# A decoder with experts on one core: written-out batches, two moved steps, and an expert stage without its own preparation block

**Profile.** One profiled execution on the slowest core, in us unless ns is written; L12 is line 12 of the kernel. 1 busy time (PEld: TensorE's weight loads), 2 busy tenths in 40 slices (PEclk: granted clock), 3 DMA queues, 4 the chain that ended last, 5 costly groups with the idle time before them and its releaser, 6 DMA issues. The chain is left out here.

```text
span 1902.1 us, 33234 instructions
## 1 busy us (share of the span) xinstructions
PE 1574.2 (83%) x10671; PEld 1007.5 (53%) x10700; DVE 1171.8 (62%) x2890; ACT 805.3 (42%) x1600; POOL 562.6 (30%) x647
## 2 busy tenths in 40 slices
PE   4699797977998979699989796998878808999995
PEld 3243486443435854434368534443764407888884
DVE  6776455547754654488456546873445456878775
ACT  3266443332665334246653351566333443333331
POOL 4111055110112451001124410011240044777775
PEclk9799998987999989789999897999988958999997
DMA  6532114222512052243121422430214242434343
GB/s 202 93 50 64 33 28 147 70 76 39 68 45 45 16 156 65 76 56 46 46 50 35 153 48 74 64 57 24 37 35 145 100 91 46 68 62 65 62 64 50
DMA packets 111909, 130.84 MB, mean 69 GB/s; under 512 B 39654, under 2 KB 92798, under 8 KB 110230
## 3 DMA queue, kind: packets, MB, share of 16 engines
q1 hardware_dynamic: 86726, 80.35, 19.3%
q0 software_dynamic: 25040, 48.67, 11.7%
HBM read 81.45 MB, written 45.61 MB: 67 GB/s over the span
## 5 line engine op out<-in xcount | busy, mean ns | idle before, releaser
L1033 ACT ACTIVATE probs<-psa 128x512 f32<-128x512 f32 (+3 forms) x928 | 427.7, 516 | 396.2 <-PE psa L1387 237.5
L1174 DVE TENSOR_REDUCE negp<-psd 128x1 f32<-128x512 f32 (+3 forms) x768 | 384.3, 552 | 127.1 <-PE psd L1378 95.8
L1376 PE MATMUL psd<-ks,qs 96*128 96x512 bf16 (+3 forms) x768 | 267.4, 362 | 38.6 <-PEq L412 17.7
L1384 PE MATMUL psa<-qs,ks 98*128 98x512 bf16 (+3 forms) x768 | 251.8, 342 | 18.2 <-DMA qs<-mrow 12.3
L1323 PE MATMUL psv<-probs,v 128*32 128x512 f32 (+4 forms) x2048 | 236.2, 536 | 0.0
L852 POOL CAST mpiece<-negp 128x16 bf16<-128x16 f32 (+1 forms) x48 | 9.6, 200 | 614.7 <-DVE negp L1159 339.3
L1376 PEld LDWEIGHTS psd<-ks,qs 96*128 96x128 bf16 x768 | 76.9, 100 | 211.2 <-DVE negp L1174 136.2
L1179 DVE TENSOR_REDUCE negp<-psd 128x2 f32<-128x308 f32 x256 | 112.9, 474 | 84.2 <-PE psd L1488 82.4
L1796 POOL DMA_INDIRECT out<-y_out,table x72 | 115.2, 1600 | 69.4 <-DVE t L1865 51.4
L1384 PEld LDWEIGHTS psa<-qs,ks 98*128 98x128 bf16 x768 | 75.8, 100 | 90.3 <-ACT probs L1033 35.9
L1378 PE MATMUL psd<-hide_q,identb 128*128 128x128 bf16 x512 | 120.3, 238 | 0.0
(11 more groups left out here) (286 smaller groups left out, 3767.8 us busy)
## 6 DMA issues: line engine op xcount, KB each, us to landing
qs<-xq_pieces SPq DMA_DIRECT2D x192, 64.0 KB, 3.0
ks<-qk_pieces SPq DMA_DIRECT2D x78, 128.0 KB, 4.2
qs<-qk_pieces SPq DMA_DIRECT2D x156, 64.0 KB, 5.4
qk_pieces<-piece POOLq DMA_DIRECT2D x24, 384.0 KB, 3.9
w_raw<-w SPq DMA_DIRECT2D x16, 512.0 KB, 5.1
xq_pieces<-piece POOLq DMA_DIRECT2D x16, 384.0 KB, 3.2
y<-x SPq DMA_DIRECT2D x4, 1024.0 KB, 5.6
xr<-x SPq DMA_DIRECT2D x4, 1024.0 KB, 5.7
```

What stands on the lines that cost most here:

```text
L1033: nc.scalar.activation(probs[:, n % PR, off:], psa[:, n % NA, off:], ACT.Exp, scale=D ** -0.5).then_inc(exp_done, 1)
L1174: nc.vector.tensor_reduce(negp[:, slot_, a // CH, at:at + 1], psd[:, u % ND, 0:b - a], AX.X, ALU.max, negate=True).then_inc(d_free, 1)
L1376: last = nc.tensor.matmul(bank[:, 0:bnd - a], qs[0:KS, i // TPC, h, i % TPC * P:(i % TPC + 1) * P], ks[0:KS, h, a:bnd], start=True, stop=n ...
L1384: last = nc.tensor.matmul(bank[:, off:], ks[0:KSM, h, j * P:(j + 1) * P], qs[0:KSM, c, h, off:], start=True, stop=not diag)
```

**Timings so far.**

| what | value |
|---|---|
| median of 3 runs | 1905.14 us (1901.35 to 1908.61) |
| profiled execution, its own time | 1903.83 us |
| its span in the trace | 1902.1 us |
| PE busy | 1574.2 us, 83% |
| DVE busy | 1171.8 us, 62% |
| ACT busy | 805.3 us, 42% |
| POOL busy | 562.6 us, 30% |
| mean granted TensorE clock | 0.901 |

**Task.**

```python
x = x + attn_block(layernorm(x))          # 16 heads, causal; inside: + attention(layernorm), + mlp(layernorm)
x = x + xattn(ctx, layernorm(x), ctx)     # softmax(q @ k.T / 4) @ v over 154 context rows, masked; @ Wo.T
x = x + ffn(layernorm(x))
# ffn
ew, ei = top_k(xt @ gate_w, 2); ew = softmax(ew)
h = gelu(einsum('td,edf->etf', xt, w1) + b1)
o = einsum('etf,efd->etd', h, w2) + b2
y = layernorm(xt + o) * ln_g + ln_b
out = einsum('et,etd->td', wE, y)         # wE: weight of the token's two experts, else 0
```

**Patch.** The loop over batches becomes a Python loop, so that four batches stand one behind the other in the program. Inside a batch, the two products of context values move behind the transposes of `y2`, one to each chunk; the transposes of `y3`'s first chunk go ahead of the down-projection of the second chunk's first pair, and VectorE writes the scaled `y3` between the fourth and the fifth hidden tile. In `moe` the preparation's programs are called at the head of the main block's programs, so that the barrier between goes. Each engine waits for the tables with a semaphore, SP waits for the scatters before it fetches, and VectorE's splitting of the expert weights is put in another order: it starts once a memset behind the scatters has run, and its last four pieces come behind the first two token tiles.

```diff
@@ middle
-    own = [(("mlp", 1, 0), 1), (("y3T", 0), KC), (("mlp", 1, 1), 1), (("xq", 0), KC)]
+    own = [(("y3T", 0), KC), (("mlp", 1, 0), 1), (("mlp", 1, 1), 1), (("xq", 0), KC)]
@@ stages
-    ... [("ctx", 2 * KC)] + chunks("y2T", KC) + [(("mlp", 0), TPC // 2)] + middle(more)
+    ... [("ctx", KC)]
+            + [(("y2T", 0), KC), (("ctx_v", 0), 1), (("y2T", 1), KC), (("ctx_v", 1), 1)] + [(("mlp", 0), TPC // 2)] + middle(more)
@@ VectorE, in a batch
                 low_parts(dve, FIRST["y2T", 0], group("y2T", 0), actT, 0)
+                context_values(0)
                 norm_scale(dve, NORMS["y2", 1], res, tok, 1)
                 hidden_low(0)
                 low_parts(dve, FIRST["y2T", 1], group("y2T", 1), actT, 1)
+                context_values(1)
...
-                hidden_low(1)
+                hidden_low(1, range(FC // 2))
                 norm_scale(dve, NORMS["y3", 0], res, tok, 0)
+                hidden_low(1, range(FC // 2, FC))
...
+                low_parts(dve, FIRST["y3T", 0], group("y3T", 0), actT, 0)
                 add_pair(dve, FIRST["mlp", 1, 0], 1, 0)
-                low_parts(dve, FIRST["y3T", 0], group("y3T", 0), actT, 0)
@@ TensorE, in a batch (the products of context values leave the place ahead of y2T)
                 for c in range(NCH):
                     pe.wait_ge(ln_done, NORMS["y2", c] + 1)
                     turn(pe, FIRST["y2T", c], tok, c)
+                    context_values(c)
...
+                pe.wait_ge(ln_done, NORMS["y3", 0] + 1)
+                turn(pe, FIRST["y3T", 0], tok, 0)
                 pe.wait_ge(hidT_ready, NCH * FC)
                 down_pair(FIRST["mlp", 1, 0], 0)
-                pe.wait_ge(ln_done, NORMS["y3", 0] + 1)
-                turn(pe, FIRST["y3T", 0], tok, 0)
                 down_pair(FIRST["mlp", 1, 1], 1)
@@ build
-    with nc.Fori(0, B - 1) as b:
-        batch(b, True)
-    batch(B - 1, False)
+    for b in range(B):
+        batch(b, b < B - 1)
@@ moe
+        if n >= E:
+            dve.wait_ge(raw_hi, n - E + 1)              # in low_of_expert
...
-    with nc.Block() as block:                           # the preparation's block
+    def prepare_sync(sp): ...                           # its programs, now functions
+    def prepare_gpsimd(pool): ...
+    def prepare_scalar(act): ...
+    def prepare_vector(dve): ...
...
             scatter(range(NT))
-            pool.sem_inc(slots_sent, 1)
-            pool.wait_ge(slots_out, (B + 1) * SCATTERS * 16)
+        nc.gpsimd.memset(sent[:], 0.0).then_inc(slots_sent, 1)
...
             dve.wait_ge(slots_sent, 1)
-            for n in LOWS_FIRST:
+        for n in range(E + E // 2):
                 low_of_expert(dve, n)
-
-    nc.all_engine_barrier(sems_to_clear=range(min(s.num for s in pre), max(s.num for s in pre) + 1))
...
         @block.sync
         def _(sp):
+            prepare_sync(sp)
...
+            sp.wait_ge(slots_out, (B + 1) * SCATTERS * 16)
             for n in range(AHEAD):
                 fetch(sp, 0, n)
...
         @block.gpsimd                                   # scalar and vector likewise; tensor waits alone
+            prepare_gpsimd(pool)
+            pool.wait_ge(b_moved, 7 * 16)
...
         @block.vector
-            for n in range(E, len(EXPERT_LOADS)):
-                low_of_expert(dve, n)
+            dve.wait_ge(tab_in0, 32)
             x_low(0, 0)
             x_low(0, 1)
+            for n in range(E + E // 2, len(EXPERT_LOADS)):
+                low_of_expert(dve, n)
...
-            pe.wait_ge(expert_low, len(EXPERT_LOADS))
+            pe.wait_ge(expert_low, E)                   # ahead of the first up; ahead of the first down: all
```

More of the change, by code:

```diff
@@ L218, in stages @@
 def stages(more):
-    return ([("attn", banks(SELF))] + chunks("oT", KC) + chunks("proj", TPC // 2) + [("ctx", 2 * KC)]
-            + chunks("y2T", KC) + [(("mlp", 0), TPC // 2)] + middle(more)
+    return ([("attn", banks(SELF))] + chunks("oT", KC) + chunks("proj", TPC // 2) + [("ctx", KC)]
+            + [(("y2T", 0), KC), (("ctx_v", 0), 1), (("y2T", 1), KC), (("ctx_v", 1), 1)] + [(("mlp", 0), TPC // 2)] + middle(more)
             + [("xattn", banks(CROSS))] + chunks("xoT", KC) + chunks("xproj", TPC // 2) + chunks("y4T", KC) + [("gate", 1), ("rank", 1)])
@@ L1195, in _, with context_values @@
                 nc.vector.memset(v2[:, :, H * VH:], 1.0).then_inc(v2_ones, 1)
-                for kt in range(2):
-                    u = FIRST["ctx"] + KC + kt
+                def context_values(kt):
+                    u = FIRST["ctx_v", kt]
                     dve.wait_ge(d_full, u + 1)
@@ L1201, in _, with hidden_low @@
                     dve.sem_inc(d_free, 1)
-                def hidden_low(c):
-                    for f in range(FC):
+                def hidden_low(c, fs=range(FC)):
+                    for f in fs:
                         n = c * FC + f
@@ L1407, in _, with context_values @@
                     last.then_inc(d_full, 1)
[L1408 to L1416, removed]
+                def context_values(kt):
+                    bank = claim(pe, FIRST["ctx_v", kt])
+                    for k in range(KC):
+                        if kt == 0:
+                            last = nc.tensor.matmul(bank[:, 0:C], ctx_s[:, k, 0:P], xwv_s[:, k, :], start=k == 0, stop=k == KC - 1)
+                        else:
+                            for r in range(Q4):
+                                last = nc.tensor.matmul(bank[r * QW:(r + 1) * QW, 0:C], ctx_s[:, k, P:S2W], xwv_s[:, k, :],
+                                                        start=k == 0, stop=k == KC - 1)
+                    last.then_inc(d_full, 1)
                 def down_pair(u, n):
@@ L1550, in moe @@
     t_s, gained = place("t", [P, 4, C], F32), place("gained", [P, 2, C], F32)
+    sent = place("sent", [P, 1], F32)
     assert top[0] <= qs_at
@@ L1592, in of_block @@
         return engine.value_load(block_map[0:1, row, k], min_val=0, max_val=most)
-    LOWS_FIRST = range(E)
     def low_of_expert(dve, n):
         w, e = EXPERT_LOADS[n]
+        if n >= E:
+            dve.wait_ge(raw_hi, n - E + 1)
         nc.vector.tensor_tensor(expert_lo[w][:, e, :], expert_raw[w][:, e, :], expert_hi[w][:, e, :].bitcast(F32), ALU.subtract).then_inc(expert_low, 1)
@@ L1617, in moe @@
     expert_low = sem("moe_expert_low")
-    pre = [raw_hi, b_in, b_hi, b_lo, b_moved, fills, cleared_b, tab_in0, m_step, first_ready, map_ready, slots_sent]
-    with nc.Block() as block:
[L1620 to L1645, removed]
-            pool.sem_inc(slots_sent, 1)
-            pool.wait_ge(slots_out, (B + 1) * SCATTERS * 16)
[L1649 to L1694, removed]
-                return a[:].to_broadcast([P, E])
-            step(nc.vector.tensor_tensor(mine[:], by_block(first), starts[:], ALU.is_ge))
-            step(nc.vector.tensor_tensor(over[:], by_block(first), ends[:], ALU.is_ge))
-            step(nc.vector.tensor_tensor(mine[:], mine[:], over[:], ALU.subtract))
-            step(nc.vector.tensor_tensor(term[:], mine[:], expert_id[:], ALU.mult))
-            step(nc.vector.tensor_reduce(map_f[:, 0:1], term[:], AX.X, ALU.add))
-            step(nc.vector.tensor_tensor(term[:], by_block(first), at_row[:], ALU.add))
-            step(nc.vector.tensor_tensor(term[:], term[:], mine[:], ALU.mult))
-            step(nc.vector.tensor_reduce(map_f[:, 1:2], term[:], AX.X, ALU.add))
-            step(nc.vector.tensor_scalar(map_f[:, 1:2], map_f[:, 1:2], float(E * N), None, ALU.add))
-            step(nc.vector.tensor_scalar(second[:], starts[:], float(P), None, ALU.add))
-            step(nc.vector.tensor_tensor(second[:], by_block(first), second[:], ALU.is_ge))
-            step(nc.vector.tensor_tensor(second[:], second[:], mine[:], ALU.mult))
-            step(nc.vector.tensor_reduce(same[:], second[:], AX.X, ALU.add))
-            step(nc.vector.scalar_tensor_tensor(out=same[:], in0=first[:], scalar=3.0 * P, in1=same[:], op0=ALU.is_ge, op1=ALU.mult))
-            step(nc.vector.tensor_scalar(chain_i[:], chain_i[:], -2, None, ALU.bitwise_and))
-            step(nc.vector.tensor_scalar(chain[:], chain_i[:], 8.0, None, ALU.mult))
-            step(nc.vector.scalar_tensor_tensor(out=map_f[:, 2:3], in0=same[:], scalar=-16.0, in1=chain[:], op0=ALU.mult, op1=ALU.add))
-            nc.vector.tensor_copy(map_i[:], map_f[:]).then_inc(map_ready, 1)
-            dve.wait_ge(slots_sent, 1)
-            for n in LOWS_FIRST:
-                low_of_expert(dve, n)
@@ L1719, in moe, with prepare_sync @@
-    nc.all_engine_barrier(sems_to_clear=range(min(s.num for s in pre), max(s.num for s in pre) + 1))
+    def prepare_sync(sp):
+        sp.dma_start(b1_raw[:], b1).then_inc(b_in, 16)
+        sp.dma_start(b2_raw[:], b2).then_inc(b_in, 16)
+        for n, (w, e) in enumerate(late):
+            sp.dma_start(expert_raw[w][:, e, :], (w1, w2)[w][e]).then_inc(raw_in[n], 16)
```

(84 more changed lines are left out.)

**After the run.** The kernel now needs 1.6% less time.

The changed kernel took 1875.63 us, the median of four runs (1871.41 to 1878.79), where the kernel before took 1905.10 us, also the median of four (1901.35 to 1908.61). The ratio is 0.984, with a 95% interval of 0.9807 to 0.9874: 29.5 us less. The forecast was 1885 us with a range of 1874 to 1896 us.

A forecast was written before the change was run, and what follows sets the result against it. The prediction took TensorE to bound the batches and the expert stage, so removed TensorE idle counts: 7 us (loop) + 6 (batches) + 7 (expert entry) = 20 us, thus 1885 us, with a range of 1874 to 1896 us.

The forecast's parts named there:

- the loop's term: Between batches: both jumps back of the batch loop go, at 3.56 us of TensorE idle each; 7 us, barriers stay.
- The batches' term: Inside each batch: context values and y3 transposes move into TensorE's waits; at most 8.4 us in four batches, 6 kept.
- the entry's: Entry to the expert stage: the barrier's own time and the scatters' delay go, and fewer split pieces precede the first tile; 7 us.
- feared stalls of a straight program on new code: Four written-out batches: code loading stalls 3.56 us at nine more places, adding 32 us, 1917 us; chance of slower 0.04.
- later waits: Inside the batches: waits further on take back some of the at most 8.4 us, so 6 us are kept.
- the barrier's own time: Expert entry: time of the barrier ahead of VectorE's second half of the split goes; part of the 7 us, not sized separately.
- the scatters' delay: Expert entry: delay of the scatters, which must still land before the fetch, goes; part of the 7 us, not sized separately.

**Why the prediction came out near the time.**

The main cause, and the largest part of the 29.5 us, is waiting and half-clock time of TensorE inside the batches. Two steps moved within each batch, tried alone, gave 11.3 us (ratio 0.9941, 0.9921 to 0.996); by the traces the stretches from the context products to the end of the MLP fell by 2.9 us in each of three batches and by 4.3 us in the fourth, 13.0 us in all. The written-out loop comes next: alone it gave 9.4 us (0.9951, 0.9927 to 0.9974), of which 7.4 us are seen in the trace. The expert stage's entry gave little: alone 1.7 us, not told from nothing. The forecast was 20 us, put together from 7, 6 and 7 us for the loop, the batches and the entry. Only the loop's term had its size. The batches' term was too small by about as much as the entry's was too large, so it is in part luck that the sum lies inside the range.

**The loop, forecast 7 us: right.** The forecast read 6.81 us of idle behind the loop's jump against 3.25 us where the loop was left, and put the difference down to the jump. With the loop alone written out, the idle was 3.27 and 2.98 us, and the batches themselves were no faster (364.9 and 368.3 us where they took 366.8 and 367.1 us). The feared stalls of a straight program on new code did not happen: the ways between batches took 1.8 us or less. What the engines do during the jump is not shown: the profile names no releaser for the 6.81 us.

**Inside a batch, forecast 6 us of at most 8.4: this term was mis-sized, by half.** The forecast counted the time of the instructions that move into waits, 1.07 us for context values and 1.04 us for y3's transposes in each batch. (1.07 us is the second product of context values; the first, 1.10 us, moved too.) The MLP's stretch gave 2.4 us a batch (53.2 to 50.8 us), since its idle times were also followed by a spell of half clock, which the forecast left out. The clock's two levels are 2.4 and 1.2 GHz, and a mean of 0.63 over the 4 us behind the 2.15 us of idle shows most of them at the lower one; there the matmuls start 0.21 us apart, and 0.12 us apart before and behind. In the twelve profiled batches with both old orders there was one such spell in every MLP: eight behind the 2.15 us of idle ahead of the second chunk's down-projection, four behind the 1.80 us ahead of the first chunk's. In the sixteen batches with both new orders, with 1.28 and 0.97 us of idle left in these places, there was none behind either. With the context values moved and y3 as before, 0.97 and 2.15 us of idle, it came in three batches of four, behind the longer one. The batch that escaped took 51.9 us in place of 53.3, so the spell costs 1.4 us and the y3 order as such 1.1 us. The Trainium skill, TensorE: Matmul & The Clock Gate, section "Part 1: The HAM clock gate", says that a monitor lowers the array's clock according to how busy TensorE has been; by that rule, the traces agree, since the same matmuls ran slow behind the longer idle times (mean clock 0.63) and fast behind the shorter (1.00).

The context's own stretch gave 0.5 to 0.7 us in three batches and 1.9 in the fourth, in place of 1.07. The forecast said that the moved products fill a wait for VectorE, and they do: the 1.56 us of idle ahead of the MLP's first product are gone, while the idle ahead of y2's transposes grew from 2.22 to 2.92 us. What took the rest back is the clock. In all twenty profiled batches with moved context values a spell came behind the 2.92 us, and the stretch ran at a clock of 0.79 to 0.80 where it was 1.00 in three batches of four before. (In the fourth it was 0.83, and that batch is the one that gained 1.9 us.) So a batch still has a spell of half clock; it now falls on the transposes of y2 and the context values and no longer on the MLP. The forecast's allowance for "later waits" that take some back named nothing that is seen: the stretch of the queries stayed at 31.0 us.

**The expert entry, forecast 7 us: too large.** Tried alone it gave 1.7 us (0.9991, 0.9974 to 1.0008), which the measurement does not tell from nothing; in the trace the stretch to the first expert product fell from 45.6 to 43.0 us, and in the mean of three profiles with the new entry (43.0, 47.5 and 46.8) against four with the old (45.6, 54.2, 50.0 and 52.4) by 4.8 us. The forecast took two things to go, the barrier's own time and the scatters' delay. The first did: from the last scatter's landing to the first fetch it took 3.3 us and takes 1.1. The second is the step that failed. Once VectorE no longer slowed them the scatters were issued faster, 16 in 19.2 us where they took 23.2 us, but they did not land earlier: 33.5 us behind the last slot conversion, where it was 32.1 us before. In part they are held back by the two 1 MB table loads that SP issues at the head of the stage. With these loads moved behind the first fetches, SP's wait fell from 20.2 to 12.7 us and the stretch from 46.8 to 41.8 us; the kernel's time, 1879.55 us against 1881.60 us, was not clearly less. The Trainium skill, DMA: Bandwidth & Descriptors, section "Queues, rings and completion order", says that a semaphore's increment lands only after every earlier write of its DMA engine, across its queues. By that rule, the traces agree in direction, 8.5 us from the last scatter's issue to the first fetch without the loads and 17.1 us with them; but the DMA engines had been idle for 10.2 us when the longer wait ended, so what the increments waited for stays open.

**What stays open.** In the first pair of traces another 9.9 us came from self-attention, cross-attention and gate, whose code is the same. In four batches they took 1095.3 us before, 1085.4 us after, 1096.0 us in the same changed kernel on another chip, and 1090.9 to 1098.0 us with single parts of the change. Their clock differs from batch to batch in every kernel (a gate stretch takes 22.7 to 26.1 us), so that share of the trace is scatter and not the change. The three parts tried alone add to 1.17%, about 22 us, and the whole gave 1.6% twice (0.9807 to 0.9874, and 0.9791 to 0.988). By their intervals this gap of some 8 us may be chance; whether the parts help each other is not settled. In the expert entry the removed barrier and VectorE's new order of splitting were always changed together, so their shares are read from the traces and were not measured apart.

**What to carry to other kernels.**

Look at what the clock does behind a wait of TensorE before pricing the wait: here an idle of 2.15 us cost another 1.4 us at half clock, and filling it with 1.04 us of transposes saved 2.5 us where the spell had been (53.3 to 50.8 us). Look also at the wait that a move makes longer: here one of 1.56 us was filled, another grew to 2.92 us, and with the half clock behind it about half of the saving was left. A wait for small DMAs is not over when they have been issued: here the last of them landed 12 us later, and two bulk loads issued before them had a part in that.

**What the runs showed that was not expected.**

- The jump back of the batch loop costs TensorE about 3.5 us (at most 1.8 us pass between batches without it, and 5.0 to 5.7 us with it), although GpSimd had its first instruction of batch 1 at 432.01 us, 1.9 us behind the last slot conversion, and TensorE only at 435.47 us.
- Idle times of 1.80 and 2.15 us, 25 us apart in otherwise dense work, are followed by one spell of half clock in all twelve batches that have both, behind the second in eight and behind the first in four; with 0.97 and 1.28 us there is none in sixteen batches.
- A scatter of slots takes GpSimd 0.96 us, and 1.93 to 1.97 us while VectorE splits expert weights (two inputs from SBUF each); with VectorE held back until the scatters were issued, all but the first two took 0.95 to 1.01 us. The first gather of tokens took 0.99 us when VectorE had done its splitting, and beside it 1.92 us in the kernel before and 4.71 us with the table loads moved; why so long there is not shown.
- With the same code, the entry stretch took 45.6 to 54.2 us from run to run and chip to chip, more than this change moved it.
